# Four waits for landed scatters in the attention half of a mixture-of-experts block

## What was changed

A helper makes GpSimd wait until n scatters of group tg have landed (each raises s_scat[k] by 16, and both groups of a pair of steps have a semaphore of their own). It is called ahead of the third, the fourth and the fifth scatter of a group with n of 2, 3 and 4, and ahead of the seventh, in the next step, with n of 6. In the drain the waits are left out, but for that ahead of the seventh scatter of the last group sent before it.

```diff
+            def scattered(tg, k, n):
+
+                pool.wait_ge(s_scat[k], (tg - k * G) * 16 + n * 16)
+                hold(pool)
+
...
                 if ok(sent) and not (drain and b > TILES):
                     softened(att_g, 0)
+                    scattered(sent, 1 - par, 6)
                     scatter(1 - par, (6,))
...
                     scatter(par, (0, 1))
                     if not drain:
                         softened(att_g, 2)
+                        scattered(send, par, 2)
                     scatter(par, (2,))
                 if ok(new):
                     root(ln1_rstd, ln1_vare, s1vare, s1rstd, s1xn, new)
                 if ok(send):
+                    if not drain:
+                        scattered(send, par, 3)
                     scatter(par, (3,))
...
                     if not drain:
                         softened(att_g, 3)
+                        scattered(send, par, 4)
                     scatter(par, (4, 5))
```

## The computation

```python
x = x + conv(_ln_c(x), W_qkv, b_qkv, W_proj, b_proj)   # window attention, 8 heads, 8x8 windows, dilation 2, shift 4
t = _to_tokens(x)
t = t + ffn(_ln_t(t), router_w, w1, w2, w3)            # 8 experts, top 2 of each token

# ffn:
logits = flat @ router_w.T
probs = softmax(logits)
topk_probs, topk_idx = top_k(probs, 2)                 # normalized to sum 1 -> gates
h = silu(flat @ w1[e].T) * (flat @ w3[e].T)            # for each expert e
out = sum over e of gates[:, e] * (h @ w2[e].T)
```

## The kernel as it stood

| what | value |
|---|---|
| time, median of 3 runs | 693.95 us (693.66 to 694.05) |
| the profiled execution's own time | 698.57 us |
| its span in the profile | 696.7 us |
| TensorE busy | 588.3 us (84%) |
| VectorE busy | 485.1 us (70%) |
| ScalarE busy | 412.1 us (59%) |
| GpSimd busy | 453.9 us (65%) |
| GpSimd, scatters to expert_rows (x144) | 146.8 us, 1,020 ns each |

### Profiler output for the unedited kernel

How to read it: one execution, slowest core, us unless ns; L and a number is a source line. 1 busy time by engine, 2 the same in 40 slices (tenths; PEclk the granted TensorE clock), 3 DMA queues, 4 the chain that set the end, 5 groups by cost and what they waited for, 6 DMA issues and landing times.

```text
span 696.7 us, 20438 instructions
## 1 busy us (share of the span) xinstructions
PE 588.3 (84%) x5361; PEld 363.5 (52%) x5361; DVE 485.1 (70%) x1712; ACT 412.1 (59%) x934; POOL 453.9 (65%) x418
## 2 busy tenths in 40 slices
PE   1899888888888889830299999999999999999990
PEld 0466656666655555630155555555555555555550
DVE  3586888888888878843077676776776776676771
ACT  1676786788777767721055565565565565565560
POOL 1111667777776677577557767676866867777676
PEclk9997999999999999955599999999999999999996
DMA  8500000100000000112324434344434434434432
GB/s 340 243 10 8 24 27 25 34 25 25 25 26 25 24 25 26 33 31 59 54 34 52 48 39 51 45 41 51 48 40 49 49 37 51 47 42 50 44 43 16
DMA packets 84338, 34.26 MB, mean 49 GB/s; under 512 B 80718, under 2 KB 81230, under 8 KB 83790
## 3 DMA queue, kind: packets, MB, share of 16 engines
q0 software_dynamic: 27792, 10.16, 14.9%
q1 hardware_dynamic: 56510, 23.68, 13.3%
HBM read 20.21 MB, written 13.41 MB: 48 GB/s over the span
## 4 chain that ended last, share of the span: by engine, by line
PE 51%; issue 3%; POOL 3%; ACT 1%; DMA 1%; DVE 1%; POOLq 0%; SPq 0%; DVEq 0%; ACTq 0%
PE bank L549 24%; PE bank L563 15%; PE bank L531 4%; POOL expert_rows L1101 2%; PE bank L554 2%; PE bank L573 1%; PE bank L550 1%; PE bank L415 1%; DMA out<-y_out,token 1%; PE bank L403 1%; PE bank L493 1%; PE bank L393 0%; POOLq L97 0%; ACT xn L613 0%; ACT pt L620 0%
## 5 line engine op out<-in xcount | busy, mean ns | idle before, releaser
L1169 POOL DMA_INDIRECT out<-y_out,token x161 | 249.9, 1552 | 104.3 <-DVE y_out L1028 65.6
L1101 POOL DMA_INDIRECT expert_rows<-rows,slot_u x144 | 146.8, 1020 | 57.1 <-issue 32.4
L549 PE MATMUL bank<-xs,w_sb 64*128 64x384 f32 x510 | 179.9, 497 | 2.5 <-issue 1.7
L550 PE MATMUL bank<-xs,w_sb 64*128 64x384 f32 x510 | 180.1, 497 | 0.0
L1062 DVE TENSOR_TENSOR hid<-gate_h,bank 128x384 f32<-128x384 f32 x255 | 140.9, 554 | 31.7 <-ACT gate_h L706 23.7
L706 ACT ACTIVATE gate_h<-bank 128x384 f32<-128x384 f32 x255 | 125.4, 492 | 54.7 <-PE bank L550 54.1
L549 PEld LDWEIGHTS bank<-xs,w_sb 64*128 64x128 f32 x510 | 92.3, 189 | 84.8 <-issue 35.2
L563 PE MATMUL bank<-hid,w_sb 128*64 128x384 f32 x612 | 110.0, 494 | 0.0
L550 PEld LDWEIGHTS bank<-xs,w_sb 64*128 64x128 f32 x510 | 92.3, 189 | 0.0
L715 ACT ACTIVATE y_odd<-bank 64x384 f32<-64x384 f32 x51 | 24.9, 488 | 84.9 <-PE bank L563 84.9
L1050 DVE TENSOR_TENSOR y_t<-y_odd,bank 64x384 f32<-64x384 f32 x51 | 27.8, 546 | 57.4 <-ACT y_odd L715 57.3
(11 more groups left out here) (128 smaller groups left out, 970.5 us busy)
## 6 DMA issues: line engine op xcount, KB each, us to landing
xin<-expert_rows SPq DMA_DIRECT2D x51, 99.0 KB
xin<-expert_rows SPq DMA_DIRECT2D x51, 96.0 KB
w_sb<-w SPq DMA_DIRECT2D x1, 3072.0 KB, 21.7
out<-y_out,token POOLq DMA_INDIRECT x161, 3.2
out<-res_all SPq DMA_DIRECT2D x18, 128.0 KB
expert_rows<-rows,slot_u POOLq DMA_INDIRECT x144
x_all<-x_win SPq DMA_DIRECT2D x1, 1664.0 KB, 8.4
res_all<-x_res SPq DMA_DIRECT2D x1, 1664.0 KB, 11.9
```

The lines of the kernel that those rows point to most:

```text
L549: pe.matmul(ps_h[c % RING], w13_sb[0:C, e, c, :], xs[0:C, :], start=True, stop=True)
L550: pe.matmul(ps_g[c % RING], w13_sb[C:2 * C, e, c, :], xs[C:2 * C, :], start=True, stop=True).then_inc(s_h, 1)
L1101: pool.indirect_dma_start(rows_dram, bass.IndirectOffsetOnAxis(ap=slot_u[:, spar, i // 2, i % 2:i % 2 + 1], axis=0), rows[:, spar, i // 2, ...
L1169: pool.indirect_dma_start(out, bass.IndirectOffsetOnAxis(ap=token[:, c:c + 1], axis=0), y_out[:, c, :], None, compute_op=ALU.add).then_inc ...
```

## A guess before measuring

With GpSimd nearly full in attention, four waits add 2.3 us a group; less 0.96 us slack, some 1.3 us remains, 18 us over fourteen groups, 17 us after other waits: 711 us, range 697 to 732 us in 8 cases of 10.

## Measured

New time over old: 1.0776, so slower.

The changed kernel takes 749.11 us (745.14 to 750.11, 8 runs) against 694.37 us before (8 runs): a ratio of 1.0776, 95% interval 1.0755 to 1.0798, or 54.7 us more.

A forecast was written before the change was run, and what follows sets the result against it.

The forecast's parts named there:

- GpSimd is nearly full, and slack is the wait for the gates: Attention half: GpSimd issues eight scatters a group almost back to back, plainly waiting only ahead of the gates' copy, 0.96 us.
- waits straight behind a scatter cost much and those with a root between cost little: Per group on GpSimd: third scatter slips 0.6 to 1.4 us, fifth 0.5 to 1.3, fourth and seventh 0 to 0.5 each.
- The cost of a wait, the landing time and 0.1 us to wake: Each added GpSimd wait costs landing, 1.76 to 2.6 us, plus 0.1 us to wake, less time already between the scatters.
- the forecast's own distances: Scatter starts on GpSimd before: second to third 1.26 us, fourth to fifth 1.38, third to fourth and sixth to seventh 2.22.
- sixth and seventh stand 2.22 us apart: GpSimd's sixth and seventh scatters were taken as 2.22 us apart, like third and fourth, so 0 to 0.5 us slip.
- the forecast's sum: The four waits together add 1.1 to 3.7 us per group on GpSimd, likeliest 2.3 us.
- the forecast's own middle: Between landing bounds of 1.76 and 2.6 us for a GpSimd scatter; the likeliest sum was 2.3 us per group.
- it reaches the end in full: The expert half starts only when all scatters have landed, so the added 17 us reaches the kernel's end in full.

## Looking back

### Why the prediction missed, and what it had right

Main cause: four times in a group GpSimd, which executes in order and had about 1 us to spare in 15, stands still until the scatter ahead has landed. That puts 3 us from start to start between two scatters where 1.26 or 2.22 us lay, 5.0 us in a group; what slack doesn't take up, 3.85 us in each of 13 groups and 4.0 us in the fourteenth, is 54 us. The medians lie 54.7 us apart; the two profiled executions lie 50.7 us apart, as the first group began 2.9 us earlier in the changed kernel's. With five small operations (inverse roots that nobody reads) on GpSimd in place of the waits, nearly as long as they were, the kernel took 744.87 us; with waits on a semaphore that had long been reached it took 696.77 us, against 696.47 us before.

- **That GpSimd is nearly full, and slack is the wait for the gates, some 0.96 us in a group.** Right in size, not quite in place. Of the 5.0 us the groups grew by 3.85, so 1.15 us was taken up. On the mean of 13 groups the stretch from the eighth scatter to the copy of the gates shrank from 2.22 to 1.44 us, which is 0.78 us; the other 0.36 us lies between the fifth and the sixth scatter, which moved from 1.62 to 1.27 us apart.
- **That waits straight behind a scatter cost much and those with a root between cost little.** Right in order. With only the two behind a root the kernel took 700.99 us (4.5 us more), with only the other two 725.6 us (29 us more).
- **The cost of a wait, the landing time and 0.1 us to wake.** This is the step that failed. The forecast took 1.76 to 2.6 us for landing and 0.1 us for waking, 1.9 to 2.7 us from start to start; no row stood behind the 0.1 us. Landing, 2.2 us, lay inside its range. Waking was mis-sized: in one group of the changed kernel a scatter starts at 271.67 us, so it has landed at about 273.87, and the next starts at 274.73, 0.86 us later. Start to start is therefore 3.0 us, above the whole range, and it counts in all four places. Against the forecast's own distances this group gives 1.73 + 0.78 + 1.68 + 0.79 = 5.0 us, where 2.3 us was likeliest and 3.7 us the most; the means of 13 groups, from 1.27, 2.24, 1.48 and 2.46 us to 3.05, 3.31, 3.08 and 3.00, give 5.0 us too.
- **That sixth and seventh stand 2.22 us apart.** Not in general. In the group of the kernel before that gave the other distances it is 2.67 us, and 2.46 us on the mean of 13 groups:

```profile
172.78 0.96 POOL L1101 DMA_INDIRECT expert_rows<-rows,slot_u  x1 [0.30 <-DVE ln_vare L776]
173.75 1.04 POOL L1096 TENSOR_TENSOR ln_rstd<-ln_vare,minus_half 128x4 f32<-128x4 f32 x1
175.45 1.03 POOL L1101 DMA_INDIRECT expert_rows<-rows,slot_u  x1 [0.65 <-issue]
```

This made the forecast's sum larger, not smaller, so it isn't why it fell short.
- **The figure for waking stood in the profile before.** The first scatter of a group there has 0.81 to 0.82 us of idle time ahead of it (1.00 us in the very first group) that ends with the index copy on GpSimd itself: that is a wait followed by a hold (a no-operation behind the wait) and a scatter, as in the change. One such scatter, and GpSimd's waits of this kind from 80 to 275 us (total, times, longest):

```profile
164.95 0.99 POOL L1101 DMA_INDIRECT expert_rows<-rows,slot_u  x1 [0.81 <-POOL slot_u L1118]
...
POOL expert_rows L1101 <- POOL slot_u L1118: 9.8, 12, 0.8
```

With 0.8 us in place of 0.1 the forecast's own middle (2.2 us landing, 3.0 us from start to start) and its own distances would have given 4.9 − 0.96 = 3.9 to 4.0 us a group, 55 us in 14 groups: 749 us. That this lies so near the 749.11 us measured is in part luck, as the slack was 1.15 us and not 0.96.
- **A mis-sized term behind a slack grows in the result.** The sum on GpSimd was short by a factor of 2.2 (2.3 us against 5.0); behind the subtraction of 0.96 us it was 1.3 us against 3.85, a factor of 3.
- **That it reaches the end in full.** Right: the expert half starts 51 us later and takes as long as before.

A page of the Trainium skill bears on the landing time: "DMA: Bandwidth & Descriptors", section "Anatomy of one DMA — SWDGE (gpsimd) path", puts a DMA from GpSimd at a fixed 2.0 us and its bytes over 436 GB/s; for 128 rows of 264 bytes that gives an estimate of 2.1 us. The trace agrees, with 2.2 us. The same section has most of that time behind the last byte; here the measurement decides otherwise. The packets of the scatter that starts at 268.67 us move only in the window from 270.15 to 270.40 us, with 0.5 us left to its landing at 270.87, and those of the scatter at 271.67 us from 273.15 to 273.65 us, with about 0.2 us left to the landing at 273.87. Quarter-microsecond windows of the changed kernel (us; busy time of TensorE's matmuls and weight loads, VectorE, ScalarE and GpSimd; granted clock; DMA share; GB/s):

```profile
270.15:270.40 0.25, 0.25 (x8) 0.11 (x4) 0.16 (x2) 0.00 (x0) 0.25 (x1) 1.00 0.45 135
...
272.90:273.15 0.25, 0.00 (x0) 0.00 (x0) 0.00 (x0) 0.25 (x2) 0.00 (x0) 1.00 0.00 0
273.15:273.40 0.25, 0.02 (x2) 0.05 (x2) 0.00 (x0) 0.25 (x2) 0.00 (x0) 1.00 0.38 118
273.40:273.65 0.25, 0.25 (x10) 0.25 (x11) 0.00 (x0) 0.25 (x2) 0.00 (x0) 1.00 0.07 17
273.65:273.90 0.25, 0.25 (x13) 0.25 (x10) 0.00 (x0) 0.25 (x2) 0.00 (x0) 1.00 0.00 0
```

One other reason can be set aside from the trace. TensorE's mean granted clock fell, from 0.944 to 0.898 over the whole span; in attention it was 1.00 from 89 to 258 us before. Windows of four groups each of the changed kernel, same columns:

```profile
110.00:187.00 77.00, 60.18 (x708) 40.70 (x707) 52.45 (x201) 47.97 (x116) 46.15 (x57) 0.88 0.07 21
187.00:264.00 77.00, 68.39 (x728) 46.29 (x727) 53.92 (x202) 47.94 (x116) 45.64 (x59) 0.81 0.08 22
```

At a clock of 0.81 four groups take 76.2 us by GpSimd's index copies, at 0.88 77.0 us. In the slower stretch TensorE is busier (68.39 us against 60.18), but the group is not longer, so the clock doesn't set the time. With the small operations in place of the waits the whole-span clock fell in the same way, to 0.902, so the fall doesn't need the waiting for landing.

### What to carry to other kernels

Before a wait is put on an engine that issues work back to back, add up what it costs from start to start: the time to completion and the time from release to the next start, and look for the second in a wait of the same form that the profile already has. Compare that with the work that lies between anyway, and with what the engine has to spare in one round; slack is taken up once per round, not once per wait: two of these waits alone, 1.6 us in a group, lengthened the group by 0.4 us, and all four, 5.0 us, by 3.85 us. A wait that is met by the time it is reached cost nothing here.

### What the runs showed of the hardware that was not expected

- A scatter of 128 rows that waits for the one ahead to land mostly starts 2.95 to 3.07 us behind it (45 of 56 distances in the changed kernel, the others up to 4.6 us), with or without an operation of 1.05 us between: 2.2 us to landing and some 0.8 us from landing to the start. A scatter that doesn't stop for anything starts 0.30 us behind the end of the last one.
- That 0.8 us belongs to a wait that really stops GpSimd: with the four waits on a semaphore long reached the gap stayed at 0.30 us. Whether it lies in the wait, in the hold behind it or in the start of the scatter was not tried.
- The DMA packets of two scatters of the changed kernel moved between 1.5 and 2.0 us behind their start, when the instruction of 1 us had ended in the profile: the length of the instruction doesn't tell when the data move.
